# Routing of the second expert layer: one chunk a body in bodies 2 to 7 of the local attention

**Profiler page.** One profiled execution on the slowest core, in us unless ns is written; L12 is line 12 of the kernel. 1 busy time (PEld: TensorE's weight loads), 2 busy tenths in 40 slices (PEclk: granted clock), 3 DMA queues, 4 the chain that ended last, 5 costly groups with the idle time before them and its releaser, 6 DMA issues.

```text
span 827.3 us, 17047 instructions
## 1 busy us (share of the span) xinstructions
PE 661.9 (80%) x5854; PEld 488.2 (59%) x5854; DVE 562.5 (68%) x1222; ACT 441.5 (53%) x605; POOL 444.2 (54%) x548
## 2 busy tenths in 40 slices
PE   1977989887769999995889999877663079999990
PEld 0434545444658999995335555545563069999990
DVE  4778778775765666667468888878654046666667
ACT  1445677665455777774332222434562047777784
POOL 4951457865761666663324444544777706666630
PEclk9999999999798999999789999988997579999996
DMA  6910000000312333325100000000113122333247
GB/s 194 304 19 0 1 13 23 27 29 20 91 59 59 91 93 90 93 67 150 48 3 24 0 1 1 1 0 14 34 52 103 51 58 79 92 89 92 79 122 212
DMA packets 69216, 53.33 MB, mean 64 GB/s; under 512 B 8656, under 2 KB 62672, under 8 KB 68880
## 3 DMA queue, kind: packets, MB, share of 16 engines
q1 hardware_dynamic: 54064, 29.95, 14.2%
q0 software_dynamic: 9088, 18.70, 6.7%
q10 hardware_dynamic: 5984, 3.61, 1.5%
HBM read 29.47 MB, written 24.87 MB: 66 GB/s over the span
## 4 chain that ended last, share of the span: by engine, by line
PE 56%; DVE 16%; POOL 13%; issue 6%; ACT 5%; DMA 3%; SPq 0%; POOLq 0%; DVEq 0%; ACTq 0%
PE psum L1944 15%; PE psum L1926 13%; POOL xg L185 10%; PE psum L735 6%; PE psum L1127 4%; PE psum L719 4%; PE psum L1118 3%; PE psum L1909 2%; PE psum L1930 2%; DVE X L108 2%; PE psum L1169 2%; DVE win_mix L1045 1%; DMA xg<-xs,slots 1%; ACT win_xn L926 1%; DVE amax_net L1336 1%
## 5 line engine op out<-in xcount | busy, mean ns | idle before, releaser
L1744 POOL DMA_INDIRECT yt<-ffn_ys,ffn_xg x156 | 149.8, 960 | 117.7 <-DVE ffn_ys L1870 93.9
L1752 ACT ACTIVATE psum<-psum,scal 128x1024 f32<-128x1024 f32 x110 | 119.6, 1088 | 134.3 <-PE psum L1930 75.8
L1944 PE MATMUL psum<-W,ffn_hh 128*128 (+1 forms) x1760 | 168.0, 221 | 1.9 <-DVE ffn_hl L1856 1.9
L1944 PE MATMUL psum<-W,ffn_hl 128*128 (+1 forms) x880 | 160.1, 221 | 0.0
L1856 DVE SCALAR_TENSOR_TENSOR ffn_hl<-psum,scal,ffn_hh 128x1024 f16<-128x1024 f32 x110 | 141.1, 1283 | 27.2 <-ACT ffn_hh L1758 20.9
L185 POOL DMA_INDIRECT xg<-xs,slots x128 | 129.1, 1009 | 49.7 <-issue 32.1
L1944 PEld LDWEIGHTS psum<-W,ffn_hh 128*128 128x128 f16 x1760 | 145.9, 99 | 7.9 <-DVE ffn_hl L1856 2.3
L1758 ACT ACTIVATE ffn_hh<-psum,scal 128x1024 f16<-128x1024 f32 x110 | 122.6, 1114 | 3.5
L1926 PE MATMUL psum<-ffn_xT,W 128*128 128x256 f16 x936 | 115.2, 273 | 0.1
L1926 PEld LDWEIGHTS psum<-ffn_xT,W 128*128 x936 | 85.9, 98 | 11.6 <-issue 0.9
L1944 PEld LDWEIGHTS psum<-W,ffn_hl 128*128 128x128 f16 x880 | 86.9, 99 | 0.0
(11 more groups left out here) (214 smaller groups left out, 1111.9 us busy)
## 6 DMA issues: line engine op xcount, KB each, us to landing
ffn_xg<-xg SPq DMA_DIRECT2D x78, 129.0 KB
rows<-yt SPq DMA_DIRECT2D x32, 256.0 KB, 4.6
staged_w<-in_exp_w SPq DMA_DIRECT2D x16, 256.0 KB, 5.3
yt<-ffn_ys,ffn_xg POOLq DMA_INDIRECT x156
xg<-filler SPq DMA_DIRECT2D x16, 129.0 KB, 2.8
X<-in_x SPq DMA_DIRECT2D x8, 256.0 KB, 4.7
xg<-xs,slots POOLq DMA_INDIRECT x128, 2.3
out<-X ACTq DMA_DIRECT2D x8, 256.0 KB, 4.3
```

Source lines behind the costliest of these rows:

```text
L1744: pool.indirect_dma_start(out=yt_d, out_offset=bass.IndirectOffsetOnAxis(ap=xg[:, k % LOADS, t, 2 * D:].bitcast(u32), axis=0), in_=ys[:, k ...
L1752: act.activation(psH[i % 2][:], psH[i % 2][:], ACT.Silu, scale=scal[:, 3:4]).then_inc(silued, 1)
L1944: last = pe.matmul(psY[i % 2][:, t * D:(t + 1) * D], h[:, i % RING, rows], w, start=(c == 0 and k == 0), stop=(c == FC - 1 and k == 2))
```

**Old kernel.**

- time, median of 3 runs: 827.52 us (826.47 to 830.87)
- the profiled execution: 829.04 us, its span 827.3 us
- granted TensorE clock, mean: 0.921
- TensorE matmul busy: 661.9 us (80%)
- VectorE busy: 562.5 us (68%)
- ScalarE busy: 441.5 us (53%)
- GpSimd busy: 444.2 us (54%)
- longest parts of the chain that ended last: TensorE 56%, VectorE 16%, GpSimd 13%, "issue" 6%

**Computes.**

```python
def attn_b(x):                      # local attention, 16 heads of 8, a window of 7 tokens
    q, k, v = x @ w_q + b_q, x @ w_k + b_k, x @ w_v + b_v
    scores = einsum('bhsd,bhskd->bhsk', q, k_win) / sqrt(8)
    attn = softmax(where(valid, scores, -inf))
    return einsum('bhsk,bhskd->bhsd', attn, v_win) @ w_o + b_o

def ffn(x):                         # 4096 tokens, 8 experts, the best 2 for each token
    base = silu(x @ base_w1) @ base_w2
    top_w, top_i = top_k(softmax(x @ router_w), 2)
    combine = zeros(T, 8).at[arange(T)[:, None], top_i].set(top_w / sum(top_w))
    h_mid = silu(einsum('th,ehf->etf', x, exp_w1))
    return base + einsum('eth,te->th', einsum('etf,efh->eth', h_mid, exp_w2), combine)

x = x + attn_b(layernorm(x))
x = x + ffn(layernorm(x))
```

**Change tried.** Bodies 2 to 7 route one chunk each (0 to 5), in one bank of the projections (`bank[2]`) in place of two banks (`bank[1]` and `bank[2]`). Pair 0 is picked in body 3 and placed in body 4, pair 1 in bodies 5 and 6. The 16 scatters of pair 0 and 12 of pair 1's are issued in bodies 4 to 7, the last four of pair 1 right behind them; the expert layer's own part starts at pair 2. In the core of the diff, `routed(n)` is the chunk of body n:

```diff
     def turn(self, pe, c):
         pe.wait_ge(self.sems["split"], self.chunks(c + 1))
-        if c >= self.banks:
-            pe.wait_ge(self.sems["logits_ready"], self.chunks(c - self.banks + 1))
+        if c:
+            pe.wait_ge(self.sems["logits_ready"], self.chunks(c))
...
+        psRoute = bank[2]
...
+        def routed(n):
+            return n - 2
+        def picked_before(n):
+            return n >= 4 and n % 2 == 0
...
# GpSimd, body
-                if n == BATCH - 2:
-                    routers[0].scatter(pool, own, 0, 0, (0,))
-                if ROUTED <= n < BATCH - 1:
-                    for c in pair(n - ROUTED):
-                        routers[c % 2].find_scales(pool, own, c)
-                own.settle()
+                if n == 4:
+                    router.scatter(pool, own, 0, 0, (0,))
+                if n == 5:
+                    router.scatter(pool, own, 0, 0, (1,))
+                if n == 6:
+                    router.scatter(pool, own, 0, 1, (1,))
+                    router.scatter(pool, own, 1, 0, (0,))
                 if n == BATCH - 1:
-                    routers[0].scatter(pool, own, 0, 0, (1,))
-                    routers[0].find_scales(pool, own, BATCH - 2)
-                    routers[0].scatter(pool, own, 0, 1, (0,))
-                    routers[0].find_scales(pool, own, BATCH - 1)
-                    routers[0].scatter(pool, own, 0, 1, (1,))
+                    router.scatter(pool, own, 1, 1, (0,))
+                if n >= 1:
+                    router.find_scales(pool, own, routed(n + 1))
+                if n == 5:
+                    router.scatter(pool, own, 0, 1, (0,))
+                if n == 6:
+                    router.scatter(pool, own, 1, 0, (1,))
+                own.settle()
+                if n == BATCH - 1:
+                    router.find_scales(pool, own, BATCH - 1)
+                    router.scatter(pool, own, 1, 1, (1,))
...
# ScalarE, body
                 if has(n, 2):
                     copy_projected(n + 2, (1, 2))
-                if n > ROUTED:
-                    for c in pair(n - ROUTED - 1):
-                        routers[c % 2].normalise(act, c)
-                        routers[c % 2].take_high(act, c)
+                if n >= 2:
+                    router.normalise(act, routed(n))
+                    router.take_high(act, routed(n))
+                    router.copy_turned(act, routed(n))
                 if has(n, 1):
                     copy_scores(n + 1)
                 if has(n, 3):
                     normalise(n + 3)
+                if n >= 2:
+                    router.copy_logits(act, routed(n))
...
# VectorE, body
                 weigh(n, range(0, 4))
+                if picked_before(n):
+                    router.place(dve, own, n // 2 - 2, psRoute)
+                if n >= 2:
+                    router.take_low(dve, routed(n))
                 if has(n, 3):
                     take_stats(n + 3)
...
+                if n == 1:
+                    router.start(dve, own)
+                if n >= 1:
+                    router.take_stats(dve, own, routed(n + 1))
+                if picked_before(n + 1) and n < BATCH - 1:
+                    router.pick(dve, own, n // 2 - 1, 0)
+                    router.pick(dve, own, n // 2 - 1, 1)
...
# TensorE, project and body
+                    if k == 1 and n >= 5:
+                        pe.wait_ge(logits_ready, BATCH + routed(n - 3) + 1)
...
+                if picked_before(n):
+                    bank_read(n)
+                    router.count(pe, n // 2 - 2, psRoute)
                 spread_heads(n, (4,))
                 if has(n, 1):
                     score(n + 1, (6,))
                 spread_heads(n, (5,))
+                if n >= 2:
+                    bank_read(n)
+                    if picked_before(n):
+                        pe.wait_ge(placed, PAIRS + n // 2 - 1)
+                    router.turn(pe, routed(n))
                 reduce(n, (0,))
                 if has(n, 1):
                     turn_scores(n + 1)
+                if n >= 2:
+                    router.route(pe, routed(n))
                 spread_heads(n, (6,))
...
# GpSimd, second expert layer
-                for m in range(1, PAIRS):
+                for m in range(2, PAIRS):
                     for r in range(TOPK):
                         router.scatter(pool, own, m, r)
```

More of the change, by code:

```diff
@@ L134, with __init__ @@
 class Router:
-    def __init__(self, rd, env, sems, bank, banks=1):
-        self.rd, self.env, self.sems, self.banks = rd, env, sems, banks
+    def __init__(self, rd, env, sems, bank):
+        self.rd, self.env, self.sems = rd, env, sems
         self.turned = bank.bitcast(fp16)
@@ L759, in gated_attention, with window_attention @@
         return Stage(run_sync, run_gpsimd, run_scalar, run_vector, run_tensor, (layer_done.sem, layer_done.at(NSTEP - 1, 1)))
-def window_attention(nc, X, routed_rows, consts, keep, bank, landed, routers, placed):
+def window_attention(nc, X, routed_rows, consts, keep, bank, landed, router, placed, logits_ready):
     mhalf, eps = routed_rows.mhalf, routed_rows.eps
@@ L834, in steps @@
                 body(n)
-        ROUTED = BATCH - PAIRS
-        def pair(m):
-            return range(2 * m, 2 * m + 2)
+        def routed(n):
+            return n - 2
+        def picked_before(n):
+            return n >= 4 and n % 2 == 0
         def has(n, ahead):
@@ L912, in run_gpsimd @@
             norm(1)
-            routers[0].mark_first(pool, own)
+            router.mark_first(pool, own)
             pool.wait_ge(edges, 4)
@@ L971, in body @@
                     normalise(n + 3)
+                if n >= 2:
+                    router.copy_logits(act, routed(n))
+                if has(n, 3):
                     copy_turned(n + 3)
@@ L976, in body @@
                     copy_projected(n + 3, (0,))
[L977 to L981, removed]
             normalise(0)
@@ L1072, in body @@
                     products(n + 2, range(3, OWN))
[L1073 to L1081, removed]
+                if n == 1:
[5 more added lines that the diff above has]
+                    router.pick(dve, own, n // 2 - 1, 1)
                 own.settle()
-            def pick(m):
-                routers[0].pick(dve, own, m, 0)
-                routers[0].pick(dve, own, m, 1)
             take_stats(0)
@@ L1098, in run_vector @@
             dve.wait_ge(layer_done.sem, layer_done.at(BATCH - 1, 1))
-            routers[0].take_stats(dve, own, BATCH - 1)
+            router.take_stats(dve, own, BATCH - 1)
             own.settle()
@@ L1172, in reduce, with bank_read @@
                         last.then_inc(reduced.sem, 1)
+            def bank_read(n):
+                pe.wait_ge(proj_read.sem, proj_read.at(min(n + 2, BATCH - 1), 2))
             def body(n):
@@ L1180, in body @@
                     score(n + 1, (2, 3, 4, 5))
-                if n >= ROUTED + 2:
-                    routers[0].count(pe, n - ROUTED - 2, bank[1])
+                if picked_before(n):
+                    bank_read(n)
+                    router.count(pe, n // 2 - 2, psRoute)
                 spread_heads(n, (4,))
@@ L1193, in body @@
                     turn(n + 3, n)
[L1194 to L1200, removed]
                 reduce(n, (2, 3, 4))
@@ L1203, in body @@
                     project(n + 3)
-                if n > ROUTED:
-                    for c in pair(n - ROUTED - 1):
-                        routers[c % 2].route(pe, c)
             turn(0)
@@ L1531, in hybrid @@
         routers = [Router(rd, everything, sems, bank[7]) for rd in range(2)]
-        window_routers = [Router(1, everything, sems, bank[1 + k], 2) for k in range(2)]
+        window_router = Router(1, everything, sems, bank[2])
         with nc.sbuf_tensor("staged_w1", [P, NETS * F], fp32) as staged_w1, \
@@ L1542, in hybrid @@
         everything = locals()
-        window = window_attention(nc, X, routed_rows, everything, ctx, bank, experts0.done, window_routers, sems["placed"])
+        window = window_attention(nc, X, routed_rows, everything, ctx, bank, experts0.done, window_router, sems["placed"], sems["logits_ready"])
         experts1 = experts(nc, 1, BATCH - 2, everything, sems, preparation, routers[1], ctx, bank, wide, window.done)
```

**Forecast.** The prediction took GpSimd's scatter stream to bound the second expert layer's opening: 26 us saved, less 4 for a later start and 2 waiting for slots, net 20 us, giving 807.5 us, 8 times in 10 between 802 and 816.

**After the run.** The edit saved 1.0% of the run time.

The changed kernel takes 820.66 us (median of 4 runs, 815.15 to 821.3), the kernel before beside it 829.19 us (826.47 to 831.59). The ratio is 0.9896, 95% interval 0.9864 to 0.9929: about 1% faster. Forecast were 807.5 us, between 802 and 816.

What follows compares the result with a forecast made beforehand.

Steps and rivals of the forecast that it cites:

- 20 fewer of them behind the last body: Second expert layer's opening: 20 fewer scatters behind the last bias, 1.29 us each, take 26 us from the stretch.
- second bound: Last pair's slots, ready at 620.0 us, need 16 scatters (21 us) after; the stream would wait about 2 us.
- So the stream starts 4 us later: Attention ahead of the second expert layer: longer by a net 4 us, so the scatter stream starts that much later.
- bodies 1 to 4 at +8 us: Attention bodies 1 to 4: added statistics, subtractions and a pick on nearly full VectorE lengthen them by 8 us.
- the last three at -5: Attention bodies 5 to 7: the same routing work leaves them, shortening them by 5 us.
- GpSimd 1 us: Bodies 5 and 6: 8 and 12 added scatters nearly fill GpSimd, costing 1 us more before the last bias.
- 20 were forecast: Net gain at the second expert layer's opening: 26 - 4 - 2 = 20 us.
- the strongest way to the other side: Routing's engine waits add 5 us to each of six bodies, holding GpSimd's additions behind scatters: about 833 us; no chance given.

**Why the prediction was wrong.**

**What held.** The second expert layer's first expert tile waits for 64 scatters (this wait is the gate of the text below), which GpSimd issues one after another at about 1.3 us each. That 20 fewer of them behind the last body would take 26 us from that stretch was right: it became 22.3 us shorter, and a wait of 3.8 us takes up the rest. The forecast named that wait too: the last pair's slots lie close behind as a second bound. From the first expert tile on next to nothing changed (160.2 and 160.9 us).

**The step that failed.** "So the stream starts 4 us later": bodies 1 to 4 at +8 us, the last three at -5, GpSimd 1 us. The attention became 12.2 us longer. That is the main cause of the small gain: 22.3 us won behind the last bias, 12.2 us lost ahead of it, 10.1 us left at the gate where 20 were forecast. The kernel went from 829.2 to 820.7 us, about 1%. Of the 8 us that were missed here 2 lie in bodies 1 to 4 (10.1 for 8) and 6 in the last three (2.0 longer, where 4 shorter were forecast). What was named as the strongest way to the other side, waits between the engines in every body and additions held back behind scatters, happened in three bodies: 3, 4 and 7.

- Bodies 1 to 4 grew by 10.1 us, near the 8 forecast, and most of it in two bodies: 3.9 in body 3 and 4.8 in body 4. The forecast added VectorE's busy times, and that its sum came near is luck: body 2, with a whole chunk's routing in it, grew by 1.0 us alone, bodies 3 and 4 by waits and a low clock that were not in the sum. For a pick is not only 3 us of VectorE. At the end of body 3 it holds back the subtraction for which TensorE waits, TensorE stands 2.65 us, and its granted clock is 0.81 over the next body (1.00 before), part of it at the lower of its two levels, 1.2 GHz against 2.4. With 11 of the pick's 13 operations left out, bodies 3, 4 and 5 lost 2.9, 3.1 and 3.2 us, the clock of body 4 was 1.00 again, body 6 gave 2.1 us back, and the last bias came 7.0 us earlier. The Trainium skill, "TensorE: Matmul & The Clock Gate", section "What's actually happening", has the same two levels and a clock that follows how busy the engine has been. By that rule a pause costs more than its own length, and the traces agree: eight score matmuls took 3.60 us at clock 1.00 and 5.82 us soon after such a pause, in a run in which TensorE issued the pair's count ahead of them.
- Body 4's growth is also one of order, not of work: the count of a pair stood behind eight score matmuls in TensorE's order, and VectorE stood 3.45 us in front of the place step, with the statistics of the next chunk behind it. With the count issued ahead of these matmuls body 4 took 23.0 instead of 26.6 us; with the place step behind the statistics, 22.6. These two causes share a piece: the 24 output matmuls at the end of body 4 took 4.62 us in the changed kernel, and 2.84 us (the full clock) both with the pick left out and with either of these two orders, though behind the latter the pause of TensorE stayed. So in these profiles this low stretch came only with the pause and the change's order together, and its 1.8 us is in the gain of every one of these runs. The same wait was in the trace before, 4.45 us in body 6, where no chunk's statistics followed; the forecast did not see that the change carries it into a body where they do.
- The last three bodies were to give back 5 us and cost GpSimd 1; they grew by 2.0. Body 6 gave 2.7. Body 5 grew by 1.2: its pick stayed, and the chunk of routing that left it had stood in time in which VectorE waits for TensorE anyway (in body 5 after the change it idles 2.6 and 2.7 us before two of its products); with the pick left out it took 20.3. That reading of body 5 is not tested by a run of its own. Body 7 grew by 3.5 us, since its first addition on GpSimd waits behind four scatters of body 6. With all 24 scatters that stood ahead of the last bias moved behind it body 7 took 7.2 instead of 10.9 us, and bodies 3 to 6 kept their lengths within 0.3 us: here a nearly full GpSimd costs where its additions are next on the chain, and nowhere else.

**The second bound.** The forecast put the wait for the last pair's slots at 2 us; it was 3.8. In the changed kernel these slots come 39 us after the last bias, much as before (40): they move with the attention, here 11.5 us later, and 16 scatters, 21 us, must follow them. Worked out from the forecast's own terms, the stream would have reached this pair at about 620.4 us (642.2 before, less 26, plus 4) and met slots at 620 if they had stayed, or at 624 moved by its 4 us: a wait of nothing or of about 4, and the second is what the kernel shows. The gate then goes by the slots: with the count issued ahead of the score matmuls the last bias came 3.7 us earlier, but the last slots and the first expert tile only 1.3, because shared tiles between bias and slots met a lower clock. With, besides, four more scatters behind the last bias (44 in place of 40), the slots came 8.2 us earlier than in the changed kernel, and then the scatter stream was the bound: the first expert tile came 3.0 us earlier, and the kernel took 815.5 us. Of that stream's length 3.6 us were a wait of GpSimd for a chunk's statistics.

**What is not shown.** The three causes (pick with its clock, wait for the count, scatters ahead of the additions) overlap: taken away one at a time they move the last bias by 7.0, 3.7 and 4.1 us, which is more than the 12.2 us of growth. The last two add up (7.8 us with the count ahead and four scatters fewer ahead of the additions), the first shares a low clock with the second. No run takes all three away together. Why two shared tiles met the lower clock in one order and not in the other was not tested.

**What to carry to other kernels.**

Work that is moved from the end of a pipeline into its steady bodies is priced by what waits behind it on its engine, not by its busy time: look for the instruction of the other engine that the moved piece delays, and for the place in the other engine's order at which the piece's own input is issued. If that makes TensorE pause, add the next stretch's matmuls at the lower clock. Before counting a long stream as the bound, compare its end with the time at which its last input is ready plus what must follow that input: here the two bounds lay 4 to 6 us apart, so that an earlier input soon ran into the stream's own length.

**What the runs showed of the hardware.**

- A VectorE multiply of 128x128 with both inputs in SBUF took 0.28 us while GpSimd issued scatters, and 3.41 us when it started within three GpSimd additions (2.50 and 1.27 us); it ended 0.2 us behind the last. The Trainium skill, "SBUF — State Buffer", section "SBUF: two separate sides", says that such an operation blocks fully while a GpSimd operation that reads SBUF holds the shared ports. The trace agrees, and the multiply waited out all three. That took 3.4 of the 4.13 us of waiting which the earlier count had saved in body 6.
- A pause of TensorE of 2.65 us was followed by a mean granted clock of 0.81 over the next 26.6 us; in the run without that pause it was 1.00. The same pause (2.64 us) was followed by 0.85 over 23.0 us where only the order of the work behind it differed.
